# Expert 1's output product and its addition to the stream, moved from after the read-back into the loop over row tiles

### Which function is being tuned?

```python
logits = x_flat @ Wr
probs = jax.nn.softmax(logits, axis=0)
vals, idx = jax.lax.top_k(probs.T, C)            # C = 512 rows for each of 8 experts
selected = x_flat[idx]
h = jax.nn.gelu(jnp.einsum('ecd,edf->ecf', selected, W1) + b1[:, None, :], approximate=False)
out_e = jnp.einsum('ecf,efd->ecd', h, W2) + b2[:, None, :]
weighted = vals[..., None] * out_e
output = jnp.zeros_like(x_flat).at[idx.reshape(-1)].add(weighted.reshape(-1, Dd))
```

### What was edited?

Expert 1's output product goes to bank 5 in the loop over the tiles, right behind expert 0's, and VectorE adds it there, before the tile is stored. The product and the addition after the read-back are gone; only the statistics are left in that place. The counts on `s_oa` and `s_oy` go by three for each tile in place of two. Both experts' hidden layers and output weights are waited for ahead of the loop. No computation is added or dropped.

```diff
--- before.py
+++ after.py
@@ -526,7 +526,7 @@
                 packed_hidden_weights(c)
                 packed_output_weights(c)
             for t in range(T):
-                sp.wait_ge(s_oa, 2 * t + 2)
+                sp.wait_ge(s_oa, 3 * t + 3)
                 sp.dma_start(stream_rows[P * t:P * t + P, :], X[:, D * t:D * t + D]).then_inc(s_ys, 16)
             sp.dma_start(Wg1.rearrange("p (i n) -> p i n", i=KD),
                          d["L1_gnn_W_T"].rearrange("(i p) n -> p i n", p=P)).then_inc(s_w1, 16)
@@ -1139,15 +1139,16 @@
             v.wait_ge(s_xs, 16 * T)
             choose(0, range(OHS))
             for t in range(T):
-                v.wait_ge(s_oy, 2 * t + 1)
+                v.wait_ge(s_oy, 3 * t + 1)
                 v.tensor_tensor(X[:, D * t:D * t + D], bank(3), X[:, D * t:D * t + D], ALU.add).then_inc(s_oa, 1)
                 if t % 2 == 0:
                     choose(t // 2, range(OHS, T))
                     number_rows(t // 2)
                     choose(t // 2 + 1, range(OHS))
-                v.wait_ge(s_oa, 2 * t + 1)
-                v.wait_ge(s_oy, 2 * t + 2)
-                add_dense(t, 4, 0)
+                for e in range(DENSE):
+                    v.wait_ge(s_oa, 3 * t + e + 1)
+                    v.wait_ge(s_oy, 3 * t + e + 2)
+                    add_dense(t, 4 + e, e)
             choose(PACKED - 1, range(OHS, T))
             number_rows(PACKED - 1)
             for c in range(PACKED):
@@ -1160,9 +1161,6 @@
                                     ALU.mult).then_inc(s_yg, 1)
             for t in range(T):
                 v.wait_ge(s_xr[t // 5], 16 * 5)
-                v.wait_ge(s_oy, 2 * T + t + 1)
-                add_dense(t, 3 + t % 2, 1)
-                v.wait_ge(s_oa, 2 * T + t + 1)
                 last = row_statistics(t)
             link(last)
             stage_barrier(v, 2)
@@ -1627,30 +1625,27 @@
                     last.then_inc(s_yc2, 1)
 
             pe.wait_ge(s_ro, 4)
-            pe.wait_ge(s_gelu, len(HIDDEN))
-            pe.wait_ge(s_ew2[0], 16)
+            pe.wait_ge(s_gelu, 2 * len(HIDDEN))
+            for e in range(DENSE):
+                pe.wait_ge(s_ew2[e], 16)
             for t in range(T):
                 if t > 0:
-                    pe.wait_ge(s_oa, 2 * t - 1)
+                    pe.wait_ge(s_oa, 3 * t - 2)
                 mm(bank(3), prob[:, P * t:P * t + P], b2, start=True, stop=True).then_inc(s_oy, 1)
                 if t % 2 == 0:
                     count_rows(t // 2)
-                if t > 0:
-                    pe.wait_ge(s_oa, 2 * t)
-                dense_output(t, 4, 0)
+                for e in range(DENSE):
+                    if t > 0:
+                        pe.wait_ge(s_oa, 3 * t - 1 + e)
+                    dense_output(t, 4 + e, e)
             count_rows(PACKED - 1)
-            pe.wait_ge(s_gelu, 2 * len(HIDDEN))
             packed_transposes(0)
-            pe.wait_ge(s_oa, 2 * T)
+            pe.wait_ge(s_oa, 3 * T)
             for c in range(PACKED):
                 packed_hidden(c)
                 if c + 1 < PACKED:
                     packed_transposes(c + 1)
                 packed_output(c)
-            pe.wait_ge(s_ew2[1], 16)
-            for t in range(T):
-                pe.wait_ge(s_yg if t < 2 else s_oa, BL * PACKED - 1 + t if t < 2 else 2 * T + t - 1)
-                dense_output(t, 3 + t % 2, 1)
             stage_barrier(pe, 2)
 
             pe.wait_ge(s_w1, 16 * 4)
```

### What does the profiler show before the change?

The page is one execution under the profiler, slowest core; times in us unless marked ns, Lnnn a source line. Parts: engine busy times, 40 slices in busy tenths (PEclk is TensorE's granted clock), DMA queues, the critical chain, the costliest instruction groups (busy, mean ns, idle before and its releaser), DMA issues.

```text
span 1953.0 us, 28424 instructions
## 1 busy us (share of the span) xinstructions
PE 1709.9 (88%) x8675; PEld 932.4 (48%) x8675; DVE 1271.1 (65%) x3337; ACT 413.2 (21%) x992; POOL 931.3 (48%) x1130
## 2 busy tenths in 40 slices
PE   5979999999789997899998789889787988988787
PEld 3428777877343443444445434434343443434332
DVE  4439888887465213811243598887879788887854
ACT  2100000000210120200122134333333333333222
POOL 1007666665301252000000477777777777777773
PEclk8979999999786898999999899999999999989889
DMA  4000000000402474200001789999999999999996
GB/s 153 0 0 2 2 2 2 2 2 2 141 1 81 131 166 97 86 0 0 0 0 66 258 345 401 409 410 409 410 410 409 409 405 408 396 398 403 408 394 256
DMA packets 118862, 384.42 MB, mean 197 GB/s; under 512 B 14188, under 2 KB 19692, under 8 KB 118746
## 3 DMA queue, kind: packets, MB, share of 16 engines
q0 software_dynamic: 97536, 348.17, 46.9%
q1 hardware_dynamic: 21210, 34.70, 5.1%
HBM read 368.73 MB, written 14.09 MB: 196 GB/s over the span
## 4 chain that ended last, share of the span: by engine, by line
PE 54%; DMA 12%; DVE 11%; POOL 8%; issue 6%; ACT 2%; DVEq 0%; POOLq 0%; SPq 0%; ACTq 0%
PE PS L1509 12%; PE PS L1796 9%; DMA ARENA<-in_L_ffn_w_dram,WREG 8%; POOL ARENA L678 6%; PE PS L1495 5%; PE PS L1678 4%; DMA XNT<-in_L_ffn_w_dram,WREG 3%; DVE ARENA L1331 3%; PE PS L1769 3%; PE PS L1592 2%; PE PS L1614 2%; PE PS L1625 2%; PE PS L1559 2%; PE PS L1715 2%; PE PS L1666 2%
## 5 line engine op out<-in xcount | busy, mean ns | idle before, releaser
L678 POOL DMA_INDIRECT ARENA<-in_L_ffn_w_dram,WREG x426 | 419.2, 984 | 439.5 <-DVE WREG L1306 291.6
L1796 PE MATMUL PS<-ARENA 128*128 128x512 f32 x852 | 415.1, 638 | 89.1 <-ACT ARENA L824 89.0
L824 ACT ACTIVATE ARENA<-ident,WREG 128x128 f32<-128x128 f32 x640 | 231.2, 396 | 526.5 <-DVE WREG L1335 330.3
L598 POOL TENSOR_TENSOR XNT<-WREG,wparts 128x128 bf16 x400 | 217.8, 567 | 251.0 <-issue 141.8
L1331 DVE CUSTOM_DVE_ANT_0 ARENA<-ARENA 128x512 f32<-128x512 f32 x426 | 278.5, 689 | 82.2 <-DMA ARENA<-in_L_ffn_w_dram,WREG 81.5
L1796 PEld LDWEIGHTS PS<-ARENA 128*128 128x128 f32 x852 | 170.1, 205 | 311.4 <-issue 169.7
L1509 PEld LDWEIGHTS PS<-XNT,WREG 128*128 128x128 bf16 x2800 | 164.0, 98 | 36.0 <-issue 32.8
L1012 DVE TENSOR_SCALAR WREG<-iota,edgef,windows 128x1280 bf16<-128x1280 int16 x280 | 167.8, 654 | 16.5 <-PE PS L1509 16.3
L1509 PE MATMUL PS<-XNT,WREG 128*128 128x128 bf16 x2800 | 173.9, 219 | 0.0
L1796 PE MATMUL PS<-XNT,ARENA 128*128 128x512 f32 x212 | 110.6, 647 | 41.4 <-ACT ARENA L824 41.4
L678 POOL DMA_INDIRECT XNT<-in_L_ffn_w_dram,WREG x106 | 104.1, 982 | 41.9 <-issue 29.6
(11 more groups left out here) (350 smaller groups left out, 2241.1 us busy)
## 6 DMA issues: line engine op xcount, KB each, us to landing
ARENA<-in_L_ffn_w_dram,WREG POOLq DMA_INDIRECT x426, 12.8
ARENA<-in_L_ffn_W_dram SPq DMA_DIRECT2D x12, 512.0 KB, 5.0
WREG<-in_L_mix_w_qkv_T_dram SPq DMA_DIRECT2D x1, 3072.0 KB, 10.6
X<-in_x_dram SPq DMA_DIRECT2D x1, 2560.0 KB, 10.7
norm_rows<-XN SPq DMA_DIRECT2D x10, 256.0 KB, 3.3
stream_rows<-X SPq DMA_DIRECT2D x10, 256.0 KB, 2.1
X<-stream_rows SPq DMA_DIRECT2D x10, 256.0 KB, 4.4
out_dram<-X SPq DMA_DIRECT2D x9, 256.0 KB
```

Of the source, the lines that this page charges most:

```text
L598: return pool.tensor_tensor(ohd[o].rearrange("p (q c) -> p q c", q=4), eq32[:, ds(b * WIN, WIN)].unsqueeze(1).to_broadcast([P, 4, WIN]), w ...
L678: pool.indirect_dma_start(slot[n % SLOTS], None, d["L1_ffn_w"], bass.IndirectOffsetOnAxis(ap=rowid[k][:, g:g + 1], axis=0)).then_inc(s_gat ...
L824: act.activation(diag[g % 4], ident[:, :], ACT.Copy, scale=vals[:, g:g + 1]).then_inc(s_dg, 1)
L1796: last = mm(bank(6 + k), diag[g % 4], slot[(t * GPT + g) % SLOTS][:, D:2 * D], start=g == 0, stop=g == GPT - 1)
```

### How fast was the old version?

| | before |
|---|---|
| time, median of 3 executions | 1960.64 us (1956.14 to 1962.68) |
| the profiled execution's own time | 1954.73 us |
| its span in the profile | 1953.0 us |
| mean granted TensorE clock of that execution | 0.939 |
| TensorE busy | 1709.9 us (88%) |
| VectorE busy | 1271.1 us (65%) |
| GpSimd busy | 931.3 us (48%) |
| loop over the tiles: first bias product to first transpose of a gathered block | 590.69 to 649.33 us |
| packed experts, up to the end of their last output product | to 751.5 us |
| addition of tile 0 after the read-back to the start of the aggregates of the statistics | 765.30 to 783.88 us |

### Faster or slower?

The edit hardly moved the run time (-0.39%).

| | before | after |
|---|---|---|
| median time | 1960.89 us (12 executions, 1956.01 to 1965.37) | 1952.39 us (12 executions, 1947.53 to 1955.56) |
| profiled execution | 1954.73 us, span 1953.0 | 1952.94 us, span 1951.2 |
| mean granted clock | 0.939 | 0.945 |

The ratio of after to before is 0.9961 (95% interval 0.9949 to 0.9972), so the change makes the kernel 0.39% faster: 7.6 us of 1960.89, between 5.5 and 10 us (the two medians in the table lie 8.5 us apart). The two profiled executions differ by only 1.8 us in their spans.

What follows compares the result with a forecast made beforehand. The loop was taken as bound by TensorE, the stretch after the read-back by a chain through expert 1's output. Loop 10 us longer less net gain 8 us gave +2 us: 1962.6 us, range 1952 to 1977.

Steps and rivals of the forecast that it cites:

- net gain of 8 us behind it: After the read-back: statistics end 11 us sooner, less 3 us for a lower clock entering the next stage.
- The stretch behind the read-back gets 11 us shorter: After the read-back VectorE has only ten statistics left, ending near 772.4 in place of 783.73, 11 us sooner.
- TensorE, idle till the barrier, starts the next stage at the lower clock, which costs 3 us: Next stage: TensorE idle from 751.5, so transposes and first products start at the lower clock, put at 3 us.
- All of the moved work lies on the path, since the loop is bound by TensorE: Loop over ten tiles: four more matmuls per tile, no idle time to take them; 18.6 us full clock, 36 half.
- The longer full-array stretches let the clock recover, and the loop grows by about 10 us: Loop over tiles: sooner clock recovery gives back some 8 to 10 us of present loss; loop about 10 us longer.
- two outputs in a row as a longer stretch of full-array work: Loop over tiles: the reason given why the clock, mostly low after counting rows, recovers sooner, giving back 8 to 10 us.
- If the clock keeps its mix of 0.69, the moved matmuls cost 25 us: Loop over tiles, strongest way to a slower end: clock mix stays about 0.69, moved matmuls cost 25 us, time 1978 us.
- if it is full throughout, the loop grows by 6 us and the time is 1958 us or a little less: Loop over tiles, full clock throughout: the loop grows by 6 us only, time 1958 us or a little less.

### Why was the prediction wrong?

The stages of four traces, two of the kernel before and two of the changed kernel, in us. The loop is the one over the row tiles; the read-back is that of the stream from memory behind the packed experts:

| stage | before | before, second | after | after, second |
|---|---|---|---|---|
| start of the loop | 590.69 | 594.17 | 591.89 | 592.43 |
| loop | 58.64 | 62.54 | 65.46 | 65.49 |
| granted clock in the loop | 0.68 | 0.62 | 0.90 | 0.90 |
| end of the loop to the issue of the read-back | 109.55 | 109.07 | 109.64 | 109.59 |
| issue of the read-back to the barrier | 24.96 | 24.88 | 13.95 | 12.80 |
| barrier to the first feature product of layer 1 | 12.67 | 12.64 | 13.10 | 13.21 |
| from there to the end | 1156.5 | 1156.8 | 1157.2 | 1156.8 |

**The main cause of the outcome.** The stretch behind the read-back of the stream lost its chain through TensorE and went from 24.9 us to between 12.8 and 14.0 us. The same products in the loop over the tiles cost less than that, because TensorE's granted clock in the loop rose from 0.62 or 0.68 to 0.90. What they cost is known only within bounds. A kernel that had the longer loop and kept the old stretch as well took 2.9 us more than the kernel before (0.4 to 5.5), and the second traces of the loop differ by 2.95 us. A kernel with the old loop, in which expert 1's output was left out behind the read-back, took 1944.37 us, 8.0 us less than the changed kernel, and the first traces of the loop differ by 6.8 us. Where products on 8 rows of the array, in the same number and with the same columns, stood in for the moved ones, the clock was 0.56, the loop took 95.4 us and the kernel 1984.75 us. By the second traces the stages from the loop on give 12.1 less, 0.5 and 3.0 and 0.6 more: 8.0 us less, against 7.6 measured. That agreement is in part luck: the loop of the changed kernel also started 1.7 us sooner in that pair, so the spans differ by 9.8 us, and those of the first pair by 1.8.

The forecast was +2 us, a difference hardly measurable, as 10 us more in the loop less a net gain of 8 us behind it. Point by point:

- *The stretch behind the read-back gets 11 us shorter.* Right: 11.0 us in the first pair of traces and 12.1 us in the second. The last copies landed 10.8 and 9.6 us after the first issue, where the forecast had 9.1, and five statistics wait for them, as expected.
- *TensorE, idle till the barrier, starts the next stage at the lower clock, which costs 3 us.* The mechanism was there (the first product behind the barrier takes 2.07 us in place of 1.12), but the size, for which no row was given, was 0.4 to 0.6 us. Before the change TensorE waited 1.66 us for VectorE's normalised rows ahead of the first transposes, and the slower small products now fall into that wait. The later transposes alternate with ScalarE's copies of 0.60 us, two for every 1.5 us in either kernel, and the clock is back when the long products begin. And before, TensorE had to recover within the old stretch: its last 32 records took 16.04 us where 0.43 us each, their pace later on, makes 13.8.
- *All of the moved work lies on the path, since the loop is bound by TensorE.* Right: TensorE is busy 96% of the loop in either kernel. Where the work put in its place kept the clock low, the loop grew by more than 30 us.
- *The longer full-array stretches let the clock recover, and the loop grows by about 10 us.* This is the step that failed. The direction was right and the size was not: the loop grew by 3.0 to 6.8 us. The clock rose further than forecast, to 0.90, which made the new loop 65.5 us where the forecast had 68.6 (58.6 and 10); that is 3.1 us. And the forecast took one trace's 58.64 us for the length of the old loop; a second trace of the same kernel has 62.54 us, which is 3.9 us more. The first trace's execution took 1954.73 us, less than any of the twelve timed ones (1956.01 at the least), so it was not a usual one. But the kernel without expert 1's output behind the read-back has the short form of the loop as well (58.72 us) in an execution close to its own median. How often the kernel before runs either form isn't shown. Even with the 6.8 us the change comes out faster (11.0 less, 6.8 and 0.4 more), as the 3 us behind the barrier were not lost.
- *The reason given for the rise, two outputs in a row as a longer stretch of full-array work, is not what did it.* With the rows counted between the two outputs, so that on every second tile they no longer stand in a row, the loop took 60.09 us, its clock was 0.94, and the kernel took 1945.81 us. In the changed kernel a bias product (8 rows) and a count (5 columns) stand one behind the other, and the clock fell there in the turns at 617.72 and 630.78, though not in those at 606.26 and 643.83. With a full-array product between the two, the clock stayed at 1.00 from 603 us to the end of the loop. So it is shown that this exchange of order goes with a higher clock. That the neighbourhood of the two lets it fall is read from the rows and was not tried by itself, and two things speak against it as the whole cause: the exchange also took away TensorE's waits of 0.35 to 0.57 us within the counts, and the changed kernel lost the clock once more right behind its loop, after a last count that has no bias product beside it. The moment at which the loop starts does not decide it: in three traces with starts up to 1.1 us apart (591.30, 591.89, 592.43) the clock fell in the same turns.
- *If the clock keeps its mix of 0.69, the moved matmuls cost 25 us; if it is full throughout, the loop grows by 6 us and the time is 1958 us or a little less.* Neither came. The first price is a little low (18.6 us at the full clock, divided by 0.69, are 27), and the second sum was wrong. A loop of 58.64 us at 0.69 loses about 18 us to the clock, and 18.6 us are added, so at the full clock it would grow by about 1 us (an estimate; with two full-clock turns of the changed kernel, 11.46 us for two tiles, it is 59.5 us in all), and the time by the forecast's other terms would be between 1953 and 1954 us. The first pair's growth of 6.8 us is close to the 6 us by luck: its clock was 0.90.

The Trainium skill, page "TensorE: Matmul & The Clock Gate", section "Part 1: The HAM clock gate (the "warmup" mystery)", says that "the default state is throttled, and activity releases the throttle". The traces agree where TensorE had been idle: after 21.39 us without work the first product behind the barrier took 2.07 us in place of 1.12. Where TensorE was at work they differ, and the measurement decides: it was busy 97% of the loop with the 8-row products, and was granted 0.56. The same section says that the warm-up differs between runs of one kernel; here the old loop took 58.64 and 62.54 us, while the new one differed by 0.1 us in three traces.

Left open: which executions of the kernel before run which form of its loop, why the start of the loop lies at 590.69 us in one trace of that kernel and at 594.17 us in the other, what exactly lets the clock fall in some turns, and where between 3 and 8 us the cost of the moved products lies.

### What carries over to other kernels?

Work moved into a TensorE-bound stage is priced by the clock of that stage after the move. Full-array products put among narrow ones can pay for most of themselves (40 records, 18.6 us at the full clock, for 3 to 8 us), and narrow ones can cost far more than their columns (95.4 against 65.5 us). Where narrow products are needed, it is worth trying to put full-array products between them in place of gathering them: here an exchange of two blocks of code was worth 6.6 us, of which 2.1 us were waits of TensorE that also went. And where the clock switches to and fro in the stage, one trace is no baseline; take a second before a difference of a few microseconds is built on it.

### What did the runs show of the hardware?

- TensorE was granted 1.2 GHz (0.50) for whole windows in which it was never idle: 633 to 643 us in the second trace of the kernel before, with 10.00 of 10 us busy. The work there was full-array products with 8-row products between them. The clock had been 0.50 in the ten microseconds before as well, which end in a count of rows.
- The same 341 matmul records with the same columns took 65.4 us or 95.4 us, depending on whether 40 of them were products on 128 or on 8 rows of the array, at a granted clock of 0.90 and 0.56.
- With an exchange in the order of the same products the clock of the loop went from 0.90 to 0.94, that of the following 100 us from 0.97 to 1.00, and the kernel became 6.6 us faster.
- The clock can fall behind a stretch at the full clock: both of these loops end at 1.00 with the same last steps, and behind them the same sixteen records took 9.22 us in the one kernel and 7.11 us in the other.
